# A fused attention and mixture-of-experts kernel: its first slots reordered, tile counts summed on TensorE, shared tiles two slots later, the first batch in four transfers

## The diff under test

- Shared tiles start in slot -1 instead of -3 and have no gap; the routed tiles keep their slots.
- The first batch of x is loaded tile by tile, two tiles issued by SP and two by ScalarE, each with a semaphore.
- The latent product of batch 0 goes ahead of the first projection; the shared weights are split in two steps.
- The inverse deviations of batch 1 are made after its own variance; those of batches 2 and 3 from a bit-level guess and three Newton steps on GpSimd. A small tanh runs ahead of the first real one.
- Counts over tiles: 16 matmuls with ones into the rank bank replace one, and VectorE's scan goes.
- Expert parts skip slot 1; the VectorE subtraction of three of them (slots 0, 2, 3) is on GpSimd. The first attention weights of the next pair are split in slot 1, not 2.

```diff
-F_AT = -3
-
-GAPS = (STILES - 3, STILES - 2)
-F_LAST = F_AT + FTILES - 1 + len(GAPS)
+F_AT = -1
+F_LAST = F_AT + FTILES - 1
...
         def part_steps(s):
-            return (s + 3,) if 0 <= s + 3 < 2 * E else ()
+            n = s + 3 - (s >= 1)
+            return (n,) if 0 <= n < 2 * E and s != 1 else ()
+        BY_POOL = tuple(n for s in range(PICK_AT, PLACE_AT + 1) for n in part_steps(s))
...
+            for i in range(0, NT, 2):
+                sp.dma_start(acc[:, i, :], x_d[0][i * P:i * P + P, :]).then_inc(ld_x0[i], 16)
...
-                pe.matmul(rank_bank[:, 0:TT * E], before[:, :], chosen[:, :], start=True, stop=True)
-                pe.matmul(rank_bank[:, TT * E:2 * TT * E], ones[:, :], chosen[:, :], start=True,
-                          stop=True).then_inc(rank_ok, 1)
+                pe.matmul(rank_bank[:, 0:TT * E], before[:, :], chosen[:, :], start=True, stop=False, skip_group_check=True)
+                for d in range(1, TT + 1):
+                    last = pe.matmul(rank_bank[:, d * E:TT * E + E], ones[:, :], chosen[:, 0:(TT + 1 - d) * E],
+                                     start=False, stop=d == TT, skip_group_check=True)
+                last.then_inc(rank_ok, 1)
...
                 hidden_rows(f)
+                if s == -LEAD:
+                    pe.wait_ge(wd_lo_ok, 2)
+                    latent(0, latent_bank)
                 project(s + 4, 0)
                 if s == -LEAD:
-                    batch_latents(s - 1)
+                    latent_rows(0)
...
-            std_of(0, slice(0, NT))
+            for i in range(1, NT, 2):
+                ac.dma_start(acc[:, i, :], x_d[0][i * P:i * P + P, :]).then_inc(ld_x0[i], 16)
+            std_of(0)
...
+            std_of(1)
             ac.wait_ge(ld_a, 16)
             ac.activation(wa_hi[:, 0, :], raw_a[:, 0:WUV], ACT.Copy).then_inc(wa_hi_ok, 1)
             m_parts(1, 0, f_bank[:, :])
-            std_of(1, slice(NT, TT))
+            ac.wait_ge(zero_ok, 2)
+            ac.activation(std[:, 2 * NT:TT], g[:, 0:2 * NT], ACT.Tanh)
...
+                if s == -LEAD:
+                    latent(b1, latent_bank)
                 swap(s + 4, 0)
                 if s == -LEAD:
-                    shared_parts()
-                    batch_latents(b1)
+                    shared_parts(0)
+                    latent_rows(b1)
+                    shared_parts(1)
...
+            def inverse_std():
+                v, r, m = (rstd[:, k, 2 * NT:TT] for k in range(3))
+                pool.wait_ge(guess_ok, 1)
+                for n in range(3):
+                    step(pool.tensor_tensor(m, r, r, ALU.mult))
+                    step(pool.tensor_tensor(m, m, v, ALU.mult))
+                    step(pool.tensor_scalar(m, m, -0.5, 1.5, ALU.mult, ALU.add))
+                    pool.tensor_tensor(v if n == 2 else r, m, r, ALU.mult).then_inc(newton_ok, 1)
+                    pool.wait_ge(newton_ok, n + 1)
...
                 if s == -LEAD:
                     shared_parts()
-                if r == 2:
-                    weights_low(q)
+                    inverse_std()
+                for n in part_steps(s):
+                    if n in BY_POOL:
+                        expert_parts(n)
+                if projections(s):
+                    weights_low(projections(s))
...
             variance(1)
+            guarded(1)
             for k in range(KD):
                 x_low(0, k, s_bank[k])
+            m_parts(1, 0, f_bank[:, :])
+            inverse_std(1)
+            normalised(1)
             variance(2)
-            variance(3)
-            guarded(1, slice(NT, TT), B)
-            m_parts(1, 0, f_bank[:, :])
-            inverse_std(1, slice(NT, TT))
-            normalised(1)
...
                 if s == PLACE_AT:
-                    place_counts()
                     place_tiles()
                     route_weights()
...
+                if s == 1 - LEAD:
+                    ve.wait_ge(newton_ok, 3)
+                    normalised(2)
...
                     batch_latents(b1)
+                    variance(3)
+                    guess_std()
...
-                    if b + 1 < B:
-                        normalised(b + 1)
+                    if b == 2:
+                        normalised(3)
```

More of the change, by code:

```diff
@@ L165, in moe_attention_kernel @@
         out_bank = [ps(f"out_acc{i}", [P, 2, D]) for i in range(2)]
+        ld_x0 = [sem(f"ld_first{i}") for i in range(NT)]
         ld_x, ld_const = [sem(f"ld_x{b}") for b in range(B)], sem("ld_const")
         ld_table, ld_a = sem("ld_table"), sem("ld_a")
+        ld_up = sem("ld_up")
         ld_raw, st_part = sem("ld_raw"), [sem(f"st_part{n}") for n in range(3)]
@@ L176, in moe_attention_kernel @@
         stats, var_ok, std_ok = sem("stats"), sem("var_ok"), sem("std_ok")
-        inv_step = sem("inv_step")
+        inv_step, guess_ok, newton_ok, pool_step = sem("inv_step"), sem("guess_ok"), sem("newton_ok"), sem("pool_step")
         xn_ok, xt_ok, xhi_ok, xlo_ok = sem("xn_ok"), sem("xt_ok"), sem("xhi_ok"), sem("xlo_ok")
@@ L189, in moe_attention_kernel @@
         m_ok, m_hi_ok, m_lo_ok = sem("m_ok"), sem("m_hi_ok"), sem("m_lo_ok")
+        pool_lo_ok = sem("pool_lo_ok")
         part_hi_ok, part_lo_ok = sem("part_hi_ok"), sem("part_lo_ok")
@@ L208, in moe_attention_kernel @@
         wd_r = probs[:, 1, 0:D].rearrange("p (k n) -> p k n", k=KD)
-        scan = xs[:, :, :].rearrange("p a d -> p (a d)")[:, 0:2 * 2 * TT * E].rearrange("p (a t e) -> p a t e", a=2, e=E)
         route_m = ysb[:, :, :].rearrange("p a d -> p (a d)")
         score, work = (route_m[:, n * TT * E:(n + 1) * TT * E].rearrange("p (t e) -> p t e", t=TT) for n in (2, 3))
-        ranks_of = route_m[:, 0:2 * TT * E]
+        ranks_of = route_m[:, 0:TT * E + E]
         latent_bank = rank_bank = out_bank[0][:, :, :].rearrange("p n d -> p (n d)")
@@ L240, in prep, with projections @@
             return (q, r) if s >= 0 and q < PAIRS else (None, None)
+        def projections(s):
+            q, r = prep(s)
+            return 1 if s == 1 else q if r == 2 and q > 1 else None
         def ffn_tile(s):
-            return s - F_AT - sum(g < s for g in GAPS) if F_AT <= s <= F_LAST and s not in GAPS else None
+            return s - F_AT if F_AT <= s <= F_LAST else None
         def routed(f):
@@ L257, in moe_attention_kernel @@
         for e in (E, *range(E)):
-            RAW_DMAS.append(RAW_DMAS[-1] + 2 * len(cuts(e * HID, HID, 2 * P)))
+            RAW_DMAS.append(RAW_DMAS[-1] + (2 * len(cuts(e * HID, HID, 2 * P)) if e < E else 0))
             RAW_DMAS.append(RAW_DMAS[-1] + sum(n * len(cuts(e * HID + a, m, P)) for n, a, m in ((1, 0, P), (2, P, REST))))
@@ L312, in expert_up @@
                         sp.dma_start(up[:, :, w, a - e * HID:z - e * HID],
-                                     src[:, :, at:at + z - a]).then_inc(ld_raw, 16)
+                                     src[:, :, at:at + z - a]).then_inc(ld_raw if e < E else ld_up, 16)
             def expert_down(e):
@@ L323, in expert_down @@
                                          src).then_inc(ld_raw, 16)
+            for i in range(0, NT, 2):
+                sp.dma_start(acc[:, i, :], x_d[0][i * P:i * P + P, :]).then_inc(ld_x0[i], 16)
             for b in range(B):
-                sp.dma_start(acc[:, NT * b:NT * b + NT, :],
-                             x_d[b].rearrange("(i p) d -> p i d", p=P)).then_inc(ld_x[b], 16)
+                if b > 0:
+                    sp.dma_start(acc[:, NT * b:NT * b + NT, :],
+                                 x_d[b].rearrange("(i p) d -> p i d", p=P)).then_inc(ld_x[b], 16)
                 if b == 0:
@@ L363, in expert_step @@
                     sp.dma_start(to[:, 0, c], f32(split[:, 0:c.stop - c.start])).then_inc(st_part[0], 16)
-                    sp.wait_ge(part_lo_ok, n)
+                    by_pool = sum(m < n for m in BY_POOL)
+                    if n - 1 in BY_POOL:
+                        sp.wait_ge(pool_lo_ok, by_pool)
+                    else:
+                        sp.wait_ge(part_lo_ok, n - by_pool)
                     sp.dma_start(to[:, 1, c], raw_f[:, c]).then_inc(st_part[(n - 1) % 2 + 1], 16)
@@ L367, in expert_step @@
                     if n == 0:
-                        sp.wait_ge(sh_hi_ok, 1)
-                        sp.wait_ge(sh_lo_ok, 1)
+                        sp.wait_ge(sh_hi_ok, 2)
+                        sp.wait_ge(sh_lo_ok, 2)
                     if n >= 2:
@@ L648, in expert_output @@
                 pe.wait_ge(glo_ok, f + 1)
+                if f == 0:
+                    pe.wait_ge(sh_hi_ok, 2)
+                    pe.wait_ge(sh_lo_ok, 2)
                 if t is not None:
@@ L675, in batch_latents @@
                     return
-                if b == 0:
-                    pe.wait_ge(wd_lo_ok, 2)
-                need(pe, ctlo_ok, b)
+                pe.wait_ge(ctlo_ok, b)
                 latent(b, latent_bank)
@@ L738, in latent_rows, with std_of @@
```

(85 more changed lines are left out.)

## The program it belongs to

```python
x = L0_attn_x                              # (4, 512, 256) f32
xn = layernorm(x)                          # over the last axis, eps 1e-5
# attention, 16 heads of 128, causal, latent of 128
q = rope(xn @ wq); c = xn @ w_down; k, v = split(c @ w_up); k = rope(k)
attn = softmax(mask(q @ k.T * 128**-0.5)) @ v @ wo
# mixture of experts, 8 experts of 176 hidden, top 2, and a shared one
s = sigmoid(xn @ gate_w.T); top, idx = top_k(s, 2); top = 2.5 * top / sum(top)
routed = sum over the 2 chosen e of top * (silu(xn @ w1[e]) * (xn @ w3[e])) @ w2[e]
shared = (silu(xn @ sw1) * (xn @ sw3)) @ sw2
return x + attn + routed + shared
```

## Baseline

| | before |
|---|---|
| median of 3 runs | 737.48 us |
| profiled execution, its own time | 736.77 us |
| its span in the trace | 734.9 us |
| mean granted TensorE clock | 0.995 |
| busy: TensorE, VectorE, ScalarE, GpSimd | 696.6, 631.9, 604.5, 542.9 us |
| chain of waits, share of the span | TensorE 71%, VectorE 13%, ScalarE 5%, issue 5%, GpSimd 4%, DMA 1% |

### One profiled run, no edit

How to read it: one execution, slowest core, us unless ns; L and a number is a source line. 1 busy time by engine, 2 the same in 40 slices (tenths; PEclk the granted TensorE clock), 3 DMA queues, 4 the chain that set the end, 5 groups by cost and what they waited for, 6 DMA issues and landing times.

```text
span 734.9 us, 15636 instructions
## 1 busy us (share of the span) xinstructions
PE 696.6 (95%) x4515; PEld 625.8 (85%) x4515; DVE 631.9 (86%) x1763; ACT 604.5 (82%) x1511; POOL 542.9 (74%) x498
## 2 busy tenths in 40 slices
PE   4788979999999999999999999999999999999985
PEld 3777867988888999999999999999999999988875
DVE  6577889999998888889888988898889888888885
ACT  3666757888878999899989899988998899988872
POOL 2544547788777788878888878877897888886890
PEclk9999999999999999999999999999999999999999
DMA  9543522444334364656456554755566555512103
GB/s 298 173 159 110 190 82 89 130 156 144 110 104 157 120 167 120 182 155 157 121 141 205 134 154 128 205 135 149 135 164 172 149 136 129 149 12 62 59 4 111
DMA packets 65507, 100.28 MB, mean 136 GB/s; under 512 B 9648, under 2 KB 38928, under 8 KB 65424
## 3 DMA queue, kind: packets, MB, share of 16 engines
q1 hardware_dynamic: 58272, 89.96, 39.7%
q0 software_dynamic: 7152, 9.34, 7.7%
HBM read 70.50 MB, written 28.78 MB: 135 GB/s over the span
## 4 chain that ended last, share of the span: by engine, by line
PE 71%; DVE 13%; ACT 5%; issue 5%; POOL 4%; DMA 1%; DVEq 0%; ACTq 0%; POOLq 0%
PE qk_proj L457 14%; PE u_acc L457 13%; PE scores L457 13%; PE out_acc L457 10%; PE ffn L457 9%; PE probs_t L560 7%; DVE acc L1283 2%; POOL swapped L938 2%; POOL rot L946 2%; DVE rot L1228 2%; ACT swapped L780 2%; DVE rot L1235 2%; DVE pt_lo L1259 1%; PE ffn L641 1%; PE ffn L615 1%
## 5 line engine op out<-in xcount | busy, mean ns | idle before, releaser
L938 POOL TENSOR_TENSOR swapped<-swapped,sin_t 128x512 f32<-128x512 f32 x128 | 167.5, 1309 | 132.2 <-DVE rot L1235 105.3
L953 POOL TENSOR_TENSOR qk_lo<-rot,qk_hi 128x512 fp32r<-128x512 f32 x128 | 164.3, 1294 | 11.3 <-ACT qk_hi L789 9.2
L1259 DVE TENSOR_TENSOR pt_lo<-probs_t,pt_hi 128x512 fp32r<-128x512 f32 x238 | 117.6, 494 | 49.4 <-ACT pt_hi L811 48.7
L800 ACT ACTIVATE probs<-scores,nbias 128x512 f32<-128x512 f32 (+3 forms) x256 | 135.1, 528 | 28.3 <-DVE nbias L1244 26.9
L780 ACT ACTIVATE swapped<-qk_proj 64x512 f32<-64x512 f32 x256 | 151.9, 593 | 6.3 <-PE qk_proj L457 1.6
L811 ACT ACTIVATE pt_hi<-probs_t 128x512 fp32r<-128x512 f32 x238 | 105.0, 441 | 32.7 <-PE probs_t L560 21.5
L1244 DVE CUSTOM_DVE_ANT_0 scores<-scores,mask 128x512 f32<-128x512 f32 (+3 forms) x256 | 125.3, 489 | 3.7 <-PE scores L457 1.6
L1283 DVE SCALAR_TENSOR_TENSOR acc<-out_acc,rsum,acc 128x256 f32<-128x256 f32 x256 | 111.1, 476 | 3.8 <-PE out_acc L457 2.0
L560 PE MATMUL probs_t<-ident,probs 128*128 128x128 f32 x604 | 106.1, 275 | 6.7 <-DVE pt_lo L1259 6.5
L1228 DVE TENSOR_TENSOR rot<-qk_proj,cos_t 128x512 f32<-128x512 f32 x128 | 87.5, 683 | 10.0 <-ACT swapped L780 9.1
L560 PEld LDWEIGHTS probs_t<-ident,probs 128*128 128x128 f32 x604 | 75.6, 140 | 22.9 <-issue 6.9
(11 more groups left out here) (189 smaller groups left out, 1918.6 us busy)
## 6 DMA issues: line engine op xcount, KB each, us to landing
wt<-expert_parts SPq DMA_DIRECT2D x39, 704.0 KB, 4.4
wt<-expert_parts SPq DMA_DIRECT2D x39, 512.0 KB, 3.9
raw_a<-in_attn SPq DMA_DIRECT2D x8, 768.0 KB, 5.3
xs_sorted<-u_lo SPq DMA_DIRECT2D x3, 1677.0 KB, 8.0
xs<-xs_sorted SPq DMA_DIRECT2D x39, 129.0 KB, 2.5
expert_parts<-split SPq DMA_DIRECT2D x8, 352.0 KB, 2.2
expert_parts<-raw_f SPq DMA_DIRECT2D x8, 352.0 KB, 2.4
ys_tokens<-mask SPq DMA_DIRECT2D x1, 2176.0 KB, 7.5
```

The costliest lines, as they stand in the source:

```text
L800: ac.activation(probs[:, m % 2, PR_AT[i]:PR_AT[i] + n], s_bank[i % 2][:, 0:n], ACT.Exp, bias=nbias[:, m % 2, i:i + 1], scale=-1.0, accum_o ...
L938: pool.tensor_tensor(swapped[:, which, :], swapped[:, which, :], sin_t[:, :], ALU.mult).then_inc(sinm_ok[which], 1)
L953: pool.tensor_tensor(qk_lo[:, m % 2, which, :], rot[:, which, :], f32(qk_hi[:, m % 2, which, :]), ALU.subtract).then_inc(rlo_ok[which], 1)
L1259: ve.tensor_tensor(pt_lo[:, c], turn_bank(m, j)[:, 0:n], f32(pt_hi[:, c]), ALU.subtract).then_inc(ptlo_ok, 1)
```

## A guess before measuring

The prediction took TensorE to bound most of the kernel, busy 398.7 of 400 us between 200 and 600 us. Gains of 7.7 us less 1.4 of costs gave 6.3, so 731.2 us, range 727.5 to 735.5.

## Measured

New time over old: 0.9949, so faster.

| | before | changed |
|---|---|---|
| median (6 runs each, same chip) | 736.53 us | 732.53 us |
| range | 735.74 to 737.50 | 732.18 to 733.43 |
| ratio | | 0.9949, 95% interval 0.9938 to 0.9959 |
| profiled execution, its own time, and span | 736.77, 734.9 us | 732.18, 730.2 us |
| busy: TensorE, VectorE, ScalarE, GpSimd | 696.6, 631.9, 604.5, 542.9 us | 696.1, 629.9, 604.3, 549.7 us |

The account below looks back on a forecast made before the run.

Parts of the forecast that it names:

- The routing, booked at 2.3 us less 1.4: Routing slot at 90 to 100 us: dropping the scan and taking an expert subtraction off VectorE gains 2.3 us, against 1.4 of costs.
- The two costs booked, 0.8 and 0.6 us: Set against the gains: 16 short rank matmuls, some 0.8 us, and expert parts on GpSimd perhaps delaying a rotation, 0.6.
- The 0.7 us of the first batch in four transfers: At the start: the 4.05 us transfer becomes four smaller ones on two queues, gaining 0.7 us.
- the 1.4 us of TensorE's wait for `wa_lo`: At the start: the latent product, now first, covers the 1.7 us wait for `wa_lo`, gaining 1.4 us.
- The tanh run ahead: Early chain: an early tanh precedes the 1.28 us tanh that held a table load, gaining 1.1 us.
- The clock dip should mostly go: At 20 to 25 us: the 3.1 us hole shrinks and the dip starting in it (0.89) mostly goes, gaining 1.0 us.
- The shared tiles, said to come back one for one: Tiles from slots -3 and -2 move to dense slots 13 and 14; their work returns there, paying only if the early chain stays covered.
- the hole at 35 to 40 us: TensorE's 2.0 us idle there, ending at a shared tile's add and batch three's normalisation, gives a gain of 1.2 us.
- the 3 us each that was estimated: Slots 13 and 14 grow by a shared tile of some 3 us each, an estimate in the slower case.
- the sum of 6.3: Whole kernel: gains of 7.7 us less costs of 1.4, so 6.3 us faster.
- The fear of a slower kernel: Early slots stay chain-bound, tiles return in full at slots 13 and 14, GpSimd stretches routing slots: 739 us; chance of slower 0.05.
- TensorE's idle time before the change was said to lie nearly all in the first 120 us: Whole kernel: the change can gain only where TensorE idles, nearly all of it in the first 120 us.

## Afterwards

### Why the prediction held in its total and missed in its parts

**Main cause.** The kernel is 4.0 us faster (736.53 to 732.53 us, ratio 0.9949, 0.9938 to 0.9959) mainly because the slots that hold the routing are ended by VectorE, and the change takes VectorE work out of them. With the routing part of the change alone, the kernel before fell from 737.26 to 734.68 us on one chip (ratio 0.9965, 0.9945 to 0.9985): 2.6 us. Below, the lead in a slot is how much earlier one VectorE product of that slot starts than in the kernel before. Over slots 0 to 3 the lead grew by 4.3 us in the changed kernel and by 4.07 with the routing part alone, and in the first 125 us TensorE's waits for `pt_lo`, which VectorE makes behind its routing work, fell from 6.3 to 2.5 us in both (4.3 us with VectorE's scan put back, 3.6 with the three subtractions put back). In the changed kernel's trace the span shrank by 4.7 us (734.9 to 730.2): the ramp gave 3.1, slots 0 to 3 gave 4.3, and slots 12 to 16 took back 2.7. The ramp's part is the unsteady one: three other traces with the same ramp had 1.2, 1.2 and 2.4 us. Of the 4.0 us, the 1.4 that the routing alone does not give belong to the ramp and the moved tiles together, and the times do not divide them.

**The routing, booked at 2.3 us less 1.4: it gave 4.3.** The scan was worth 1.93 us in slot 2 (with it and its single matmul put back that slot lost this), not its four adds alone: a copy, a total of counts and a rank add went too. That kernel took 736.75 us (ratio 0.9996), more than the scan explains: its profiled execution also came 1.3 us later to the first slot, with matmuls of 512 columns 0.42 us or more apart up to the twelfth. The three subtractions moved to GpSimd were worth 1.0 us (put back on VectorE: 0.60 in slot 1, 0.43 in slot 3, and 734.51 us, ratio 0.9965). Another 0.8 us of slot 2's 2.76 is shared by the expert part no longer made in slot 1, the attention weights split one slot earlier, and the clock, which was at 0.83 from 90 to 100 us before and 1.00 after; no run tells these apart. The two costs booked, 0.8 and 0.6 us, were the author's estimates and did not appear: the 16 count matmuls take 0.54 us on TensorE, and putting the single one back left slot 1 as it was (a gain of 0.81 and 0.82 us over before); no slot grew by GpSimd's three subtractions.

**The 0.7 us of the first batch in four transfers and the 1.4 us of TensorE's wait for `wa_lo`, to be covered by the latent product: nearly all swallowed.** These are steps that failed. Batch 0's statistics did start 1.14 us earlier (3.67 for 4.81 us). But batch 1's statistics stand ahead of batch 0's low halves `xn_lo` on VectorE, and it takes them in that order: ScalarE had `xn_hi` ready by 10.17 us, yet VectorE waited for batch 1 until 10.42 and started `xn_lo` at 12.35 us. The order was the same before the change; then the data of batch 1 was there when VectorE came to it at 9.85 us, while the changed kernel's VectorE comes at 8.57 us and waits until 10.42. The new order adds two steps: batch 1's variance is prepared ahead of `xn_lo` on VectorE (0.17 us), and ScalarE's root of batch 1, which waits for that (2.30 us idle, until 12.47), stands ahead of `wa_hi`. Before (start us, us, engine, line, operation, tiles):

```profile
9.85 1.40 DVE L1052 BATCH_NORM_STATS2 bn<-acc 128x6 f32<-128x256 f32 x4
...
11.44 0.83 ACT L751 ACTIVATE wa_hi<-raw_a 128x768 fp32r<-128x768 f32 x1
11.58 1.26 DVE L1079 TENSOR_TENSOR xn_lo<-scores,xn_hi 128x512 fp32r<-128x512 f32 x2
...
14.26 0.77 PE L457 MATMUL qk_proj<-xn_hi,wa_hi 128*128 128x512 f32 x1 [1.65 <-POOL wa_lo L919]
```

Changed:

```profile
10.42 1.41 DVE L1121 BATCH_NORM_STATS2 bn<-acc 128x6 f32<-128x256 f32 x4 [1.85 <-DMA acc<-in_x]
...
12.35 1.28 DVE L1160 TENSOR_TENSOR xn_lo<-scores,xn_hi 128x512 fp32r<-128x512 f32 x2
12.59 0.83 ACT L779 ACTIVATE wa_hi<-raw_a 128x768 fp32r<-128x768 f32 x1
...
13.77 0.77 PE L474 MATMUL out_acc<-xn_hi,m_hi 128*128 128x512 f32 x1 [2.53 <-DVE xn_lo L1160]
```

The 1.85 us in brackets is VectorE waiting for batch 1's transfer; `xn_lo` and `wa_hi` come 0.8 and 1.15 us later than before, and the latent product, meant to cover the wait for `wa_lo`, waits itself. TensorE starts 0.5 us earlier, and by the first cosine product the lead is 0.01 us. With VectorE's low halves made first and ScalarE's root last, TensorE started at 11.09 us, its waits for `xn_lo` in the first 60 us fell from 3.7 to 0.4 us, and the kernel took 729.34 us (728.27 to 730.28) where the changed one took 733.25 (730.62 to 734.15) on the same chip. With the first batch loaded by one transfer, TensorE started at 13.65 us and the kernel took 731.52 us (ratio 0.9929, 0.9910 to 0.9949, against 0.9938, 0.9919 to 0.9957, of the changed kernel beside it): no gain from the four transfers shows.

**The tanh run ahead, so that its table load leaves the chain, booked at 1.1 us: real where it was, partly lost behind it.** TensorE's wait for `c_lo` near 22 us fell from 3.1 to 1.7 us, and its next transposes came at 22.55 instead of 24.30 us. Each trace has two table loads of 1.28 us, one at the line of the first square root and one at that of the first tanh. Before (start us, us, engine, line, operation):

```profile
0.73 1.28 ACT L742 ACT_TABLE_LOAD   x1 [0.73 <-PEq L1458]
...
21.90 1.28 ACT L737 ACT_TABLE_LOAD   x1
23.20 0.19 ACT L737 ACTIVATE ysb<-u_acc 128x24 f32<-128x24 f32 x1
```

Changed:

```profile
1.64 1.28 ACT L767 ACT_TABLE_LOAD   x1 [1.64 <-PEq L1535]
...
13.91 1.28 ACT L783 ACT_TABLE_LOAD   x1
```

So the 1.28 us that the prediction gave to the tanh are the load, and the tanh itself takes 0.19 us; in the changed kernel the load comes with the early tanh (L783), off the chain. Then the second latent product waited 1.2 us for its `xn_lo`, a wait that a shared tile had covered before, and ran its six matmuls in 2.90 us at a clock of 0.50, instead of in 1.39 at 1.00. By the next slot the lead was 0.38 us; in the second trace of the same kernel, where the clock stayed at 1.00 from 20 to 30 us, it was 1.07.

**"The clock dip should mostly go", booked at 1.0 us: it did not.** Before, TensorE idled 3.1 us up to 24.30 us, and the clock was 0.89 and 0.77 in the two stretches from 20 to 30 us. It fell inside the hole, as the prediction read it (columns of the earlier trace rows, clock third from the end):

```profile
23.00:23.50 0.50, 0.00 (x0) 0.00 (x0) 0.01 (x1) 0.44 (x3) 0.50 (x1) 1.00 0.00 0
23.50:24.00 0.50, 0.00 (x0) 0.00 (x0) 0.50 (x2) 0.00 (x0) 0.43 (x1) 0.89 0.00 0
24.00:24.50 0.50, 0.20 (x1) 0.21 (x2) 0.24 (x2) 0.00 (x0) 0.00 (x0) 0.50 0.00 0
```

That a shorter hole would keep the clock up was the author's estimate, and the runs do not show it. In the changed kernel's first trace TensorE idled 1.7 us up to 22.55 us and 1.2 us up to 25.97 us, and the clock was 0.87 and 0.50; it had fallen before the second of these holes. Nor do they show that shorter holes bring more of the lower level: the second trace of the same kernel has holes of 1.7 and 1.6 us in the same places and a clock of 1.00 in both stretches. It was at 0.50 from 35 to 40 us instead, where the first was at 1.00, and fell 2.6 us behind the first between slots -3 and -2. So the dip moved and did not go: over the first 125 us the mean granted clock was 0.97 before, and 0.97 and 0.96 in the two traces of the changed kernel. The slow matmuls at the start differ from trace to trace as well: the first latent product's six matmuls all started 0.42 us or more apart in the first trace of the changed kernel, in its second only from the third on (0.39 to 0.43), and none with the first batch in one transfer.

**The shared tiles, said to come back one for one and so booked at zero: a gain in the ramp, a price later.** With the tiles put back in their old slots, the lead grew by only 0.2 us from the first slot of the ramp to slot -1, where a trace with the moved tiles and the same start and clock grew by 3.65. In these traces, then, the moved tiles are all of the ramp's gain, and the rest of the reordering, booked at 5.4 us with the hole at 35 to 40 us, gave nothing net while the tiles stood there. The times leave room for some: the kernel with the tiles put back took 733.57 us (ratio 0.9947, 0.9933 to 0.9961), 1.1 us less than with the routing part alone, with overlapping intervals. The hole from 35 to 40 us, booked at 1.2 us, went from 2.0 to 1.35 us.

Later, slots 12 to 16 took back 2.7 us in the changed kernel. Of this, 0.9 us went without any moved tile, because the expert parts run one slot later and the ScalarE split of the last one stands ahead of a rotation, which the prediction left out. The tiles add the other 1.8, less than the 3 us each that was estimated; they fill 0.9 us in which TensorE otherwise waits there, and what they would cost without the later parts is not known. With the tiles put back the time is within the noise of the changed kernel's (ratios 0.9947 and 0.9949), so that moving them pays is shown in the traces only.

So the total was partly luck: against the profiled pair's 4.7 us, the sum of 6.3 had 5.4 us too much for the ramp without the tiles and 3.4 too little for the routing, and left out the tiles' net gain of about 1.3 (3.1 less 1.8) and the 0.9 lost to the later expert parts. The fear of a slower kernel, routing slots stretched by GpSimd, did not come about in any slot. And TensorE's idle time before the change was said to lie nearly all in the first 120 us; the trace has 25 of its 38 us there.

### What to carry to other kernels

When a transfer is made to land sooner, follow its data to the engine that ends the wait: an engine that has a later transfer's work ahead of it in its order can give the whole gain away (statistics 1.14 us earlier, the first cosine product 0.01 us), and putting the work whose data is there first can be worth more than the transfer (3.9 us in the times here, against nothing that shows). An order that cost nothing while the later data was always there first can begin to cost when the engine arrives earlier (VectorE then waited 1.85 us). In slots where one engine ends last, price what leaves that engine and little else (the scan's 1.93 us and the three subtractions' 1.0); in dense slots, price moved work by the idle time that the slot still had (0.9 us of it here, and a price of 1.8 for the tiles). And the ramp had a spread of its own here (leads of 1.2 to 3.1 us from the same code), so compare several traces before putting a microsecond down to an edit.

### What the runs showed of the hardware

- In the changed kernel's first trace the clock fell after a hole of 1.7 us in TensorE's work (up to 22.55 us; granted 0.86 from 23 to 24 us, 0.50 from 24 to 25), and the lower level stood through 5 us in which TensorE was busy for 4.03 (0.50 from 25 to 30 us). In its second trace the same hole left the clock at 1.00.
- At the very start of the changed kernel's first trace the granted clock is printed as 1.00 from 10 to 15 us, yet matmuls of 512 columns start 0.43 us apart (14.34, 14.76, 15.19 us) where later ones (16.90, 17.14, 17.37 us) start 0.23 us apart. From 26.53 to 28.24 us, where the clock is printed as 0.50, they are 0.43 us apart too. That spacing, not the printed clock, showed the lower level at the start.
- One kernel's times differ along with the clock: the changed kernel took 730.62 to 734.15 us on one chip, at a mean granted clock of 0.995 in the two fastest executions and 0.990 to 0.993 in the other four.
